# A rope moved from VectorE to GpSimd, with a new order of work, in a kernel of modulation, attention and FFN

### What is the reference?

```
cond:  styles = cond_512 @ (affine_w / 8).T + affine_b;  y = (x * styles) @ weight.T * dcoefs, clipped to +-256
attn:  q, k, v = 16 heads of 8 from y;  q, k = rope(q), rope(k)        # q * cos + turned(q) * sin
       a = softmax(causal(q @ k.T / sqrt(8))) @ v;  x1 = x + a @ Wo.T + bo
cond2: weight, bias = per batch, (cond_512 @ W_dec + b_dec) @ V;  o2 = x1 @ weight + bias
ffn:   h = gelu(o2 @ (alpha1 * sign(w1)).T + b1);  out = x1 + h @ (alpha2 * sign(w2)).T + b2
x: 8 batches of 256 x 128, float32
```

### What was edited?

- Rope: for batches 2 to 7 GpSimd makes the cosine product, both sine halves and the sum, ahead of its split into parts. Batch 0's whole rope runs on DVE; batch 1 keeps its cosine on GpSimd and the rest on DVE.
- The fixed rows of the third slot of QS and KS are copied by two DMAs from slot 0, issued by ACT, where DVE wrote them before.
- The large loads (W_dec, x of batches 2 to 7, W12 and others) are issued on ACT's DMA queue from the start, beside the first loads on SyncE's queue.
- The loads of QS and KS are cut in two halves of eight heads, each with a semaphore of its own, and the maxima of the first half wait for the first half alone; the two rows of the maxima in QS are zeroed by DMA from batch 2 on.
- `pv` is cut in two calls per half; both halves of batch s-1 are multiplied in tick 0 of stage s. The lists of all engines have a new order, in the prologue, in the ticks and behind the loop.

```diff
-            sp.dma_start(WDEC[:, :], wdec).then_inc(in_dec, 16)
-            sp.dma_start(X[:, 2 * L:], xT[:, 2 * L:]).then_inc(in_x, 16)
-            sp.dma_start(MATS[:, :], mats).then_inc(in_mats, 16)
-            sp.dma_start(VDEC[:, :], vdec).then_inc(in_vdec, 16)
-            sp.dma_start(W12[:, :, :], w12).then_inc(in_ffn, 16)
-            sp.dma_start(W12N[:, :, :], w12n).then_inc(in_ffn, 16)
...
             def stack_rows(b):
                 s = b % SLOTS
                 sp.wait_ge(scratch[b % 2], 64 * (b // 2 + 1))
-                sp.wait_ge(rows_set, 2 * (s + 1))
+                if s < 2:
+                    sp.wait_ge(rows_set, 2 * (s + 1))
+                else:
+                    sp.wait_ge(third_set, 32)
                 if b >= SLOTS:
-
                     sp.wait_ge(st_psum, 12 * (b - SLOTS + 1))
-                    sp.dma_start(QS[s][MROW:MROW + 2, :, :], zeros2).then_inc(stack[s], 16)
-                q, k = (SCR[b % 2][i].rearrange("n (d h) t -> (n d) (h t)", d=D) for i in range(2))
-
-                sp.dma_start(QS[s][0:16, :, :].rearrange("p h t -> p (h t)"), q[0:2 * D]).then_inc(stack[s], 16)
-                sp.dma_start(KS[s][0:32, :, :].rearrange("p h t -> p (h t)"), k[0:4 * D]).then_inc(stack[s], 16)
-                sp.dma_start(QS[s][16:48, :, :].rearrange("p h t -> p (h t)"), q[0:4 * D]).then_inc(stack[s], 16)
-                sp.dma_start(KS[s][32:48, :, :].rearrange("p h t -> p (h t)"), k[0:2 * D]).then_inc(stack[s], 16)
+                if b >= 2:
+                    sp.dma_start(QS[s][MROW:MROW + 2, :, :], zeros2).then_inc(stack[s][0], 16)
+                for half in range(2):
+                    hs = slice(8 * half, 8 * half + 8)
+                    q, k = (SCR[b % 2][i].rearrange("n (d h) t -> (n d) h t", d=D)[:, hs, :]
+                            .rearrange("p h t -> p (h t)") for i in range(2))
+                    Q, K = (S[s][:, hs, :].rearrange("p h t -> p (h t)") for S in (QS, KS))
+                    sp.dma_start(Q[0:16], q[0:2 * D]).then_inc(stack[s][half], 16)
+                    sp.dma_start(K[0:32], k[0:4 * D]).then_inc(stack[s][half], 16)
+                    sp.dma_start(Q[16:48], q[0:4 * D]).then_inc(stack[s][half], 16)
+                    sp.dma_start(K[32:48], k[0:2 * D]).then_inc(stack[s][half], 16)
...
-            def pv(b, half):
-                pe.wait_ge(exp_done, 12 * b + 6 * half + 6)
-                if half == 0:
+            def pv(b, half, g):
+                if g == 0:
+                    pe.wait_ge(exp_done, 12 * b + 6 * half + 6)
+                if half == 0 and g == 0:
                     wait(pe, x1_ready, b)
                     pe.wait_ge(v_ready, b + 1)
                 px, cols = 6 * (b % 2) + 3 * half, half * L
-                for g in range(2):
-                    for j in range(4):
-                        mm(POUT[32 * j:32 * j + 32, cols:cols + L], values(b, 0, half, g, j),
-                           PX[:, px + g, j * L:(j + 1) * L], start=(g == 0), stop=False, skip_group_check=True)
-                    for j in range(4):
-                        m = mm(POUT[32 * j:32 * j + 32, cols + P:cols + L], values(b, 1, half, g, j),
-                               PX[:, px + 2, (4 * g + j) * P:(4 * g + j + 1) * P], start=False, stop=(g == 1),
-                               skip_group_check=True)
-                m.then_inc(o_psum, 1)
+                for j in range(4):
+                    mm(POUT[32 * j:32 * j + 32, cols:cols + L], values(b, 0, half, g, j),
+                       PX[:, px + g, j * L:(j + 1) * L], start=(g == 0), stop=False, skip_group_check=True)
+                for j in range(4):
+                    m = mm(POUT[32 * j:32 * j + 32, cols + P:cols + L], values(b, 1, half, g, j),
+                           PX[:, px + 2, (4 * g + j) * P:(4 * g + j + 1) * P], start=False, stop=(g == 1),
+                           skip_group_check=True)
+                if g:
+                    m.then_inc(o_psum, 1)
             def turn_out(b):
...
             y_product(0)
             qk_product(0)
+            v_product(0)
+            y_product(1)
             decode(0)
-            v_product(0)
+            qk_product(1)
             decode(1)
-            y_product(1)
+            v_product(1)
             decode(2)
-            qk_product(1)
+            y_product(2)
+            scores_for_max(0, 0)
+            scores_for_max(0, 1)
+            scores_for_max(0, 2)
+            scores_for_max(0, 3)
+            scores_for_max(0, 4)
+            scores_for_max(0, 5)
+            qk_product(2)
+            scores_for_max(0, 6)
+            scores_for_max(0, 7)
+            v_product(2)
+            scores_for_max(0, 8)
+            scores_for_max(0, 9)
+            scores_for_max(0, 10)
+            turn_max(0, 0)
             decode(3)
-            v_product(1)
-            y_product(2)
-            qk_product(2)
-            scores_for_max(0, 0)
-            v_product(2)
-            for n in range(1, 8):
-                scores_for_max(0, n)
-            turn_max(0, 0)
-            for n in range(8, 12):
-                scores_for_max(0, n)
-
+            scores_for_max(0, 11)
             for s in range(B - 1):
                 front, tail = s + 3 < B, s > 0
                 for tick in range(12):
-                    if tick == 7:
-                        turn_max(s + 1, 0)
+                    if tick == 0 and tail:
+                        pv(s - 1, 0, 0)
+                        pv(s - 1, 0, 1)
+                    if tick == 3 and tail:
+                        turn_out(s - 1)
+                    if tick == 4 and front:
+                        qk_product(s + 3)
                     if tick == 6 and tail:
                         turn_heads(s - 1)
-                    if tick == 8 and tail:
+                    if tick == 9:
+                        turn_max(s + 1, 0)
+                    scores_for_max(s + 1, tick)
+                    if tick == 0 and tail:
+                        pv(s - 1, 1, 0)
+                        pv(s - 1, 1, 1)
+                    if tick == 0:
+                        turn_max(s, 1)
+                    if tick == 2 and front:
+                        y_product(s + 3)
+                    if tick == 6 and front:
+                        v_product(s + 3)
+                    if tick == 6 and tail:
                         out_product(s - 1)
-                    if tick == 10 and front:
-                        v_product(s + 3)
-                    scores_for_max(s + 1, tick)
-                    if tick == 1:
-                        turn_max(s, 1)
-                    if tick == 1 and tail:
-                        pv(s - 1, 1)
-                    if tick == 3 and front:
-                        y_product(s + 3)
-                    if tick == 4 and tail:
-                        turn_out(s - 1)
-                    if tick == 5 and front:
-                        qk_product(s + 3)
                     scores(s, tick)
-                pv(s, 0)
-
-
...
+            def load_bulk():
+                act.dma_start(WDEC[:, :], wdec).then_inc(in_dec, 16)
+                act.dma_start(X[:, 2 * L:], xT[:, 2 * L:]).then_inc(in_x, 16)
+                act.dma_start(MATS[:, :], mats).then_inc(in_mats, 16)
+                act.dma_start(VDEC[:, :], vdec).then_inc(in_vdec, 16)
+                act.dma_start(W12[:, :, :], w12).then_inc(in_ffn, 16)
+                act.dma_start(W12N[:, :, :], w12n).then_inc(in_ffn, 16)
+
+            def copy_rows():
+                act.wait_ge(rows_set, 2)
+                act.dma_start(QS[2][MROW + 2:, :, :], QS[0][MROW + 2:, :, :]).then_inc(third_set, 16)
+                act.dma_start(KS[2][MROW:, :, :], KS[0][MROW:, :, :]).then_inc(third_set, 16)
+
...
             load_root()
+            load_bulk()
+            modulate(0)
             demodulation_root()
-            modulate(0)
             modulate(1)
             demodulate(0)
             take_qk(0)
             take_v(0)
+            demodulate(1)
+            part1(0)
+            take_qk(1)
             modulate(2)
-            part1(0)
-            demodulate(1)
+            copy_rows()
+            take_v(1)
+            mean_magnitudes()
+            part1(1)
+            demodulate(2)
+            take_qk(2)
+            modulate(3)
+            take_v(2)
+            take_max(0, 0)
             take_decoded(0)
-            take_qk(1)
             take_decoded(1)
-            take_v(1)
-            modulate(3)
-            part1(1)
             take_decoded(2)
-            demodulate(2)
             take_decoded(3)
-            take_qk(2)
-            signs()
-            take_v(2)
-            mean_magnitudes()
             part1(2)
-            take_max(0, 0)
-
             for s in range(B - 1):
                 front, tail = s + 3 < B, s > 0
                 for tick in range(12):
-                    if tick == 1:
+                    if tick == 0:
```

(218 more changed lines are left out.)

### What did one profiled run look like?

How to read it: one execution, slowest core, us unless ns; L and a number is a source line. 1 busy time by engine, 2 the same in 40 slices (tenths; PEclk the granted TensorE clock), 3 DMA queues, 4 the chain that set the end, 5 groups by cost and what they waited for, 6 DMA issues and landing times.

```text
span 195.2 us, 4092 instructions
## 1 busy us (share of the span) xinstructions
PE 157.6 (81%) x1574; PEld 110.0 (56%) x1574; DVE 123.3 (63%) x219; ACT 104.5 (54%) x213; POOL 40.9 (21%) x43
## 2 busy tenths in 40 slices
PE   1395854699597889779779779778899899999993
PEld 1131333368466767667657657666788655554461
DVE  1088909996876797797698789756694320422333
ACT  3324458045655774774675576744681858536500
POOL 6020254700360341143044036040000000000000
PEclk9999555556969999999999999979999999999998
DMA  4895747233532613613803513371000000001102
GB/s 129 244 351 202 152 120 147 39 88 84 107 104 60 116 55 89 134 30 85 165 5 110 136 37 109 53 152 18 2 5 3 2 2 3 0 0 54 54 0 107
DMA packets 13329, 16.37 MB, mean 84 GB/s; under 512 B 1623, under 2 KB 11463, under 8 KB 12533
## 3 DMA queue, kind: packets, MB, share of 16 engines
q1 hardware_dynamic: 13311, 16.13, 32.9%
HBM read 10.62 MB, written 5.37 MB: 82 GB/s over the span
## 4 chain that ended last, share of the span: by engine, by line
PE 28%; issue 28%; POOL 14%; DVE 11%; DMA 8%; ACT 6%; SPq 3%; DVEq 0%; POOLq 0%; ACTq 0%
PE PST L546 5%; PE PSM L564 5%; POOL RC L818 5%; POOL REST L825 4%; DMA QS<-NM 4%; POOL PARTS L831 4%; DVE RS L891 3%; DMA X<-xT 3%; PE POUT L433 3%; DVE RP L899 2%; ACT PARTS L653 2%; DVE MX L906 2%; POOL PARTS L828 2%; PE PIN L534 2%; DMA decoded<-UDEC 2%
## 5 line engine op out<-in xcount | busy, mean ns | idle before, releaser
L906 DVE TENSOR_REDUCE MX<-PSM 128x2 f32<-128x512 f32 (+1 forms) x96 | 62.0, 682 | 13.0 <-PE PSM L378 12.6
L668 ACT ACTIVATE PX<-PST 128x512 f32<-128x512 f32 x96 | 54.0, 599 | 26.2 <-PE PST L411 23.0
L378 PE MATMUL PSM<-KS,QS 128*128 128x128 bf16 x256 | 38.3, 240 | 0.1
L376 PE MATMUL PSM<-KS,QS 65*128 65x128 bf16 x128 | 24.4, 243 | 8.5 <-DVE MX L906 8.2
L818 POOL TENSOR_TENSOR RC<-QK,ROPE 128x512 f32<-128x512 f32 x8 | 13.7, 1710 | 62.0 <-ACT QK L646 62.0
L378 PEld LDWEIGHTS PSM<-KS,QS 128*128 128x128 bf16 x256 | 23.2, 108 | 4.2 <-issue 2.1
L410 PE MATMUL PST<-QS,KS 128*128 128x128 bf16 x128 | 22.4, 228 | 2.6 <-DMA QS<-NM 2.5
L891 DVE TENSOR_TENSOR RS<-QK,ROPE 64x512 f32<-64x512 f32 x16 | 18.7, 1171 | 6.5 <-ACT QK L646 6.2
L411 PE MATMUL PST<-QS,KS 65*128 65x128 bf16 x128 | 22.5, 229 | 0.0
L433 PE MATMUL POUT<-PX,VA 128*32 128x256 f32 x256 | 21.3, 397 | 0.0
L376 PEld LDWEIGHTS PSM<-KS,QS 65*128 65x128 bf16 x128 | 13.5, 109 | 12.4 <-DVE MX L906 11.3
(11 more groups left out here) (92 smaller groups left out, 236.4 us busy)
## 6 DMA issues: line engine op xcount, KB each, us to landing
parts<-PARTS SPq DMA_DIRECT2D x32, 128.0 KB, 1.9
KS<-parts SPq DMA_DIRECT2D x8, 256.0 KB
QS<-parts SPq DMA_DIRECT2D x8, 256.0 KB
QS<-parts SPq DMA_DIRECT2D x8, 128.0 KB
KS<-parts SPq DMA_DIRECT2D x8, 128.0 KB
PX<-wdec SPq DMA_DIRECT2D x1, 967.5 KB, 7.5
X<-xT SPq DMA_DIRECT2D x1, 768.0 KB, 9.4
outT<-PX SPq DMA_DIRECT2D x3, 256.0 KB, 2.4
```

What stands on the lines that cost most here:

```text
L376: mm(out[:, at:at + P], QS[s][0:KST, h, q], KS[s][0:KST, h, 0:P], start=True, stop=True)
L378: m = mm(out[:, at:at + P], QS[s][:, h, q], KS[s][:, h, q], start=True, stop=True)
L668: nc.scalar.activation(PX[:, 6 * (b % 2) + u // 2, 512 * (u % 2):512 * (u % 2) + 512], PST[(12 * b + u) % 3][:, :], ACT.Exp, scale=float(D ...
L906: v.tensor_reduce(MX[:, b % 2, t, h0:h0 + nh], PSM[(12 * b + n) % 3][:, :].rearrange("p (h k) -> p h k", h=nh), AX.X, ALU.max) \
```

### How long did it take before?

| | us |
|---|---|
| median of 3 runs (lowest, highest) | 199.34 (197.89, 200.69) |
| profiled execution: time, span | 197.5, 195.2 |
| busy PE, DVE, ACT, POOL (span 195.2) | 157.6, 123.3, 104.5, 40.9 |

### What did the forecast say?

The prediction took PE and DVE together to bound stages 0 to 4, and PE the rest, above all the FFN. It summed 199.3 - 7.5 (stages) - 4.5 (prologue) = 187.3 us, range 181 to 194.

### Faster or slower?

Faster: a run takes 5.6% less time than it did.

The changed kernel takes 188.66 us (median; 186.44 to 189.79) against 198.84 us of the kernel before: a ratio of 0.944 (95% interval 0.932 to 0.956). The ratio is taken over the runs in the faster of two states alone, without the one of 189.79 us. The profiled execution took 186.44 us, with a span of 184.6 us, where the kernel before had a span of 195.2 us.

The account below looks back on a forecast made before the run.

Parts of the forecast that it names:

- the first term: Five loop stages with a front: sines and sum leave DVE, about 10 us per stage remains; 1.5 us gained each, 7.5 us.
- the second: Prologue: 5.3 us of batch 2's sine, sum and third-slot rows leave DVE's list; 4.5 us gained if stacked rows have landed.
- the third: The rest of the time, the FFN above all: PE-bound and unchanged, no gain.
- the rope's result is needed nearly two stages later: Stages with a front: GpSimd can take three more operations of at most 1.77 us, idle for a third or more.
- an unlikely case: Large loads delay first ones some 4 us, copies hold batch 0's rows, value product stalls stages: 204 us; slower 0.05.
- The bunched value product: Both halves at a stage's start: ACT waits there; in the bad case ACT and DVE stall, eating what DVE gave up.

### Why the time came out near the forecast, though two of its terms were far off

The prediction had three terms: 7.5 us from the five stages with a front, 4.5 us from the prologue, nothing from the rest; 187.3 us in all, and 188.66 us was measured. The total was right because two errors cancelled: by the two profiles the first term gave 7 us more than forecast, the second 10 us less, the third 1.6 us more. That the sum came so close is luck.

- **Main cause of the gain: the five stages, 15.49 to 12.73 us each, 14.45 us together.** They came down by two parts of the change together, the rope's move to GpSimd and the new order of the engines' lists. TensorE (PE) sets the pace of a stage: before, it waited 2.2 us per stage, 1.6 for ScalarE's copies of a batch's output and 0.6 for VectorE's maxima; now it waits 0.4 us. The prediction saw only PE and VectorE wait for each other before, and so the smaller of these waits. It took 1.5 us per stage, since it put PE's own work near 13 us and feared that the value product, bunched at the stage's start, would stall ScalarE. That term was mis-sized: PE was busy for 13.06 us before and is for 12.30 of the 12.73 us now, so 13 us were no floor.
- **The mechanism was only half right.** The prediction gave the whole stage gain to the 3.05 us of sines and sum taken from DVE. With the rope on GpSimd alone, in the old order, the kernel took 206.7 us, slower than before, and a stage 16.76 us. The step that failed is "the rope's result is needed nearly two stages later": the stacked rows are, but ScalarE takes the first bfloat16 part out of the sum and came to it in tick 8 of its list. The rope takes GpSimd 5.35 us where the two engines together took 3.66; ScalarE stood 2.89 us, and the exponentials behind it in the list stood with it. In the changed kernel this does little harm (ScalarE waits 0.4 us per stage for the sum) only because the new order takes that part in tick 11, a move that the prediction didn't speak of.
- **One instruction decides whether the relief pays.** With the rope on GpSimd and that first part moved to tick 11, all else in the old order, the stage was 14.20 us and the kernel took 191.8 us. With the part put back into tick 8 in the changed kernel, the stage was 16.78 us and the kernel took 203.6 us; in that stage PE's granted clock fell to 0.90, so that its work, too, took 1.7 us longer.
- **The rest of the order is worth about as much as the rope.** In the new order with sines and sum on DVE the stage was 13.93 us and the time 195.6 us. So the way from 15.49 to 12.73 splits into 1.56 us for the order and 1.20 us for the rope, or, the other way round, 1.29 us for the rope with the late first part and 1.47 us for the rest of the order. Which of these other moves (the two halves of the value product side by side, the earlier clip and normalisation) gives how much was not separated. By the waits, it is with these other moves that PE no longer stands 1.6 us per stage for ScalarE's copies of the output: with the rope on GpSimd and the first part late, it still did.
- **The prologue term had the wrong sign.** The prediction saw DVE's list free some 5 us earlier and took 4.5 us of it, if the stacked rows had landed. They hadn't: the first maximum starts at 37.54 us where it was 34.83, after a wait of 7.7 us, and up to the maxima of batch 1 the prologue loses 5.5 us. The first load of stacked rows was issued 5.6 us later than before, as the x of batch 1, which ScalarE's list takes before it goes on with batch 0, landed late, and PE's first product of the maxima followed 10.6 us behind it where it was 7.8. The prediction named both causes, but as an unlikely case. With the large loads put back on the first queue the first maximum came at 31.38 us and the kernel took 181.8 us (0.924 of the kernel before, where the changed kernel has 0.944); with the two copies replaced by DVE's writes it came at 33.53 us and the kernel took 183.7 us (0.932). So the large loads on a second queue are a loss by themselves, clear of noise; for the copies the trace says so, while the intervals of the times overlap. How far the two add up was not run.
- **The bunched value product, which the prediction counted as a risk, cost little.** Standing at the stage's start, it leaves ScalarE waiting 1.7 us per stage for the maxima, by the waits of the changed kernel, but PE itself waits only 0.4 us for anything, and PE is what the stage is made of now. That is read from the waits; no run took this move back alone.
- **The rest** was forecast as unchanged and gave 1.6 us.

### What carries over to other kernels?

When work goes to a slower engine, look for the first consumer in another engine's list, not for the last one: an engine takes its list in order, so a result that is late by a few us holds up everything behind the instruction that wants it, and the cure may be to move that one instruction. A busy share says which engine can take the work, not whether the longer chain fits. And large loads that nobody needs yet are best kept behind the small first ones on the same queue: with the large ones on a second queue, most of the small loads here took two to three times as long.

### What did the runs show of the hardware?

**GpSimd and VectorE on SBUF.** In the kernel before, the chain of waits shows batch 0's second sine on DVE, begun at 13.87 us:

```profile
13.87 1.66 DVE RS L891
```

GpSimd's cosine ran from 13.20 to 14.97 us beside it and took 1.77 us, where it takes 1.27 alone; a sine takes 0.69 us alone. That is as if the two took turns by whole instructions. The Trainium skill's page "SBUF — State Buffer", section "SBUF: two separate sides", describes such a lock that is held for a full instruction, against VectorE operations with two SBUF inputs among others; the durations agree. In the stages of the changed kernel GpSimd's products stay at 1.27 to 1.33 us beside VectorE's maxima, which read PSUM.

**DMA issue under load.** Behind the two copies (624 and 640 KB, SBUF to SBUF), issued on ACT's queue at 24.66 and 25.64 us, SyncE's issue of the second load of stacked rows took 3.57 us; with VectorE's writes in place of the copies the same issue took 0.42 us. The queue of SyncE:

```profile
26.27 0.34 SPq L280 DMA_DIRECT2D QS<-parts  x1
26.65 3.57 SPq L281 DMA_DIRECT2D KS<-parts  x1
30.26 1.20 SPq L282 DMA_DIRECT2D QS<-parts  x1
```

So a copy on another queue delays not only the data but also the engine that issues the next transfers. Why the issue itself takes longer, no run here shows.
